# Two streams become three in a decoder kernel: attention and MLP on different pairs, mask strips, fp32 output products

**Profiler page.** One profiled execution on the slowest core, in us unless ns is written; L12 is line 12 of the kernel. 1 busy time (PEld: TensorE's weight loads), 2 busy tenths in 40 slices (PEclk: granted clock), 3 DMA queues, 4 the chain that ended last, 5 costly groups with the idle time before them and its releaser, 6 DMA issues.

```text
span 1525.0 us, 45658 instructions
## 1 busy us (share of the span) xinstructions
PE 1418.9 (93%) x17339; PEld 1210.7 (79%) x17339; DVE 1031.2 (68%) x2389; ACT 781.3 (51%) x1882; POOL 383.5 (25%) x564
## 2 busy tenths in 40 slices
PE   1689999999999999999999999999999999999966
PEld 1667888978888797878888787888888888888845
DVE  3336867677686767677676767768676776858654
ACT  3054646556464644646464555636455464646422
POOL 3012231322323232232223113222312322232300
PEclk9899999999999999999999999999999999999998
DMA  8100000000000000000000000000000000000000
GB/s 221 30 15 17 2 16 10 9 17 2 24 2 23 4 9 17 2 25 2 23 3 9 17 5 21 2 24 2 9 18 9 17 2 24 2 10 2 9 2 8
DMA packets 41704, 25.26 MB, mean 17 GB/s; under 512 B 24221, under 2 KB 40129, under 8 KB 41537
## 3 DMA queue, kind: packets, MB, share of 16 engines
q1 hardware_dynamic: 40928, 22.04, 5.4%
q0 software_dynamic: 608, 0.54, 0.2%
HBM read 18.38 MB, written 4.19 MB: 15 GB/s over the span
## 4 chain that ended last, share of the span: by engine, by line
issue 63%; POOL 20%; PE 11%; DVE 2%; DMA 1%; ACT 1%; POOLq 1%; SPq 0%; DVEq 0%; ACTq 0%
POOL probs L489 7%; PE bank L1244 3%; POOL rstd_t L495 3%; POOL xres L507 3%; POOL k L514 2%; POOL k L522 1%; POOL xres L485 1%; PE bank L1662 1%; POOL rstd_t L477 1%; PE bank L1466 1%; PE bank L1264 1%; PE bank L1384 1%; DMA brow<-in_L_xattn_mlp_b_dram 1%; PE bank L1426 1%; DMA wq<-in_L_xattn_q_w_dram 1%
## 5 line engine op out<-in xcount | busy, mean ns | idle before, releaser
L489 POOL TENSOR_TENSOR probs<-probs,rec 128x512 f32<-128x512 f32 x128 | 133.1, 1040 | 370.3 <-DVE rec L868 369.1
L495 POOL TENSOR_TENSOR rstd_t<-vare,minus_half 128x1 f32<-128x1 f32 x96 | 54.1, 564 | 663.9 <-DVE vare L832 663.9
L939 DVE TENSOR_REDUCE nmax_t<-bank 128x4 f32<-128x512 f32 x256 | 161.8, 685 | 87.3 <-PE bank L1426 85.1
L676 ACT ACTIVATE pts<-bank,key_add 128x512 f32<-128x512 f32 x256 | 154.9, 688 | 73.6 <-PE bank L1456 73.6
L619 ACT ACTIVATE probs<-bank,nmax_t 128x128 f32<-128x128 f32 x512 | 146.4, 383 | 16.1 <-DVE nmax_t L861 16.1
L954 DVE RECIPROCAL recT<-bank 128x256 f32<-128x256 f32 x64 | 112.5, 1757 | 30.9 <-PE bank L1466 29.7
L627 ACT ACTIVATE pts_t<-bank 128x512 f32<-128x512 f32 x128 | 76.8, 600 | 61.5 <-PE bank L1333 60.1
L861 DVE TENSOR_REDUCE nmax_t<-bank 128x4 f32<-128x512 f32 x128 | 86.2, 685 | 21.1 <-PE bank L1324 21.1
L866 DVE TENSOR_REDUCE sum<-probs 128x4 f32<-128x512 f32 x128 | 86.8, 678 | 19.6 <-ACT probs L619 19.6
L593 ACT ACTIVATE k<-bank 128x512 f32<-128x512 f32 x64 | 38.2, 597 | 103.9 <-PE bank L1264 103.4
L987 DVE CAST g_hi<-g_f 128x512 fp32r<-128x512 f32 x64 | 32.9, 514 | 79.1 <-PE bank L1244 53.6
(11 more groups left out here) (205 smaller groups left out, 4265.3 us busy)
## 6 DMA issues: line engine op xcount, KB each, us to landing
x_in<-in_x_dram SPq DMA_DIRECT2D x16, 256.0 KB, 3.5
out_dram<-xres SPq DMA_DIRECT2D x32, 128.0 KB, 1.7
c_in<-in_ctx_dram SPq DMA_DIRECT2D x16, 192.0 KB, 3.1
stage<-in_L_xattn_mlp_w_dram SPq DMA_DIRECT2D x2, 1024.0 KB, 6.5
c_in<-in_ctx_dram SPq DMA_DIRECT2D x16, 64.0 KB, 3.2
stage<-in_L_xattn_Wq_dram SPq DMA_DIRECT2D x1, 1024.0 KB, 15.5
stage<-in_L_xattn_Wo_dram SPq DMA_DIRECT2D x8, 128.0 KB, 13.3
m_in<-in_mask_BxS_bf_dram SPq DMA_DIRECT2D x64, 16.0 KB, 6.2
```

The lines of the kernel that those rows point to most:

```text
L489: nc.gpsimd.tensor_tensor(probs0[:, g % 3], probs0[:, g % 3], rec0[:, g % 4, :].unsqueeze(2).to_broadcast([P, 4, T]), ALU.mult) \
L495: nc.gpsimd.tensor_tensor(rstd_t[:, b:b + 1], vare[:, b:b + 1], minus_half[:, b:b + 1], ALU.pow) \
L676: nc.scalar.activation(pts[:, s].rearrange("p h q -> p (h q)"), bank("sT", 4 * u + s)[:], ACT.Exp, bias=key_add[:, u // 2, u % 2:u % 2 + 1 ...
L939: nc.vector.tensor_reduce(nmax_t[:, :, s, :, 0], bank("s", 4 * u + s)[:].rearrange("p (t r k) -> p t r k", t=T1, r=2), AX, ALU.max, negate ...
```

**Old kernel.**

| | before |
|---|---|
| median of three runs | 1524.73 us |
| profiled execution: time, span | 1526.72 us, 1525.0 us |
| TensorE busy | 1418.9 us (93%), 17339 instructions |
| TensorE weight load busy | 1210.7 us (79%) |
| VectorE busy | 1031.2 us (68%), 2389 instructions |
| ScalarE busy | 781.3 us (51%), 1882 instructions |
| GpSimd busy | 383.5 us (25%), 564 instructions |
| mean granted clock of TensorE | 0.989 |

**Task.**

```python
def _L0_xattn_ref(x, context, Wq, Wk, Wv, Wo, bo, gamma, beta):
    h = _layernorm(x, gamma, beta)
    Q, K, V = h @ Wq, context @ Wk, context @ Wv          # 16 heads of 64
    attn = softmax(einsum('bihd,bjhd->bhij', Q, K)) * scale
    return x + (attn @ V) @ Wo + bo

def _decoder_block(x, enc, tgt_mask, enc_mask, ...):
    h = _layernorm(x, ln1_w, ln1_b)
    q, k, v = h @ qkv_w + qkv_b                           # 16 heads of 16
    attn = einsum('bhtd,bhsd->bhts', q, k) * scale
    attn = where(causal, -inf, attn); attn = where(tgt_mask, -inf, attn)
    x = x + (softmax(attn) @ v) @ proj_w + proj_b
    h = _layernorm(x, ln2_w, ln2_b)
    q, k, v = h @ q_w + q_b, enc @ k_w + k_b, enc @ v_w + v_b
    attn = where(enc_mask, -inf, einsum('bhtd,bhsd->bhts', q, k) * scale)
    x = x + (softmax(attn) @ v) @ out_w + out_b
    h = _layernorm(x, ln3_w, ln3_b)
    return x + gelu(h @ mlp1_w + mlp1_b) @ mlp2_w + mlp2_b
```

**Modification.** The MLP leaves stream B and becomes stream C, which works on pair h = i - 1, with its own residual tile, statistics and layer norm tiles; a turn interleaves pairs h, i and j = h, h+1, h+2. There are two turns to fill and two to drain, and 14 with all three streams. Orders of all engines and the bank table are new. The identity times mask products become four products on strips of 32 rows; the causal mask is put on by products of 32-row strips with 32-column blocks, in the plain and in the turned scores. Queries go from PSUM straight to the two head halves on VectorE, keys on ScalarE; the intermediate tiles and GpSimd's key split are gone. The output products of the later attentions take float32 operands unsplit. Addition of NaN to rows with all keys masked ("poison") is dropped.

```diff
...
-        PRE, MORE, LAST = range(3)
+        PRE0, PRE1, MORE, LAST1, LAST2 = range(5)
+        ALIVE = {PRE0: ("A",), PRE1: ("AB", "A"), MORE: ("ABC", "ABC"), LAST1: ("BC", "ABC"), LAST2: ("C", "BC", "ABC")}
...
-            turn(None, 0, PRE)
-            with nc.Fori(0, TURNS - 1, engines=(act.engine,), hint_back_edge=True) as i:
-                turn(i, i + 1, MORE)
-            turn(TURNS - 1, None, LAST)
+            turn(None, None, 0, PRE0)
+            turn(None, 0, 1, PRE1)
+            with nc.Fori(1, TURNS - 1, engines=(act.engine,), hint_back_edge=True) as i:
+                turn(i - 1, i, i + 1, MORE)
+            turn(TURNS - 2, TURNS - 1, None, LAST1)
+            turn(TURNS - 1, None, None, LAST2)
...
+                for p in range(2):
+                    for t in range(T1):
+                        k = nc.scalar.activation(k1[:, p, t, b * T:(b + 1) * T], bank("k1", b)[:, t * T:(t + 1) * T], ACT.Identity,
+                                                 scale=halves[:, p:p + 1], bias=half_bias[:, 1, t, p:p + 1])
                 k.then_inc(S["k1_done"], 1)
...
             def split_queries(i, u):
-                dve.wait_ge(S["q_full"], at("q_full", i, u + 1))
+                dve.wait_ge(S["q_ready"], at("q_ready", i, u + 1))
+                src = bank("q2" if u >= 2 else "q1", u % 2)
                 for p in range(2):
-                    q = nc.vector.tensor_scalar(q1[:, u % 2, p], qf[:], halves[:, p:p + 1], None, ALU.mult)
+                    for t in range(T1):
+                        q = nc.vector.tensor_scalar(q1[:, u % 2, p, t, :], src[:, t * T:(t + 1) * T], halves_q[:, p:p + 1],
+                                                    half_bias[:, 2 * (u // 2), t, p:p + 1], ALU.mult, ALU.add)
                 q.then_inc(S["q_split"], 1)
...
             def scale_out(i, u):
...
-                nc.vector.tensor_tensor(outT[:], bank("pv", u)[:, 0:D], recT[:], ALU.mult).then_inc(S["mu"], 1)
-            def outT_low(i, u):
-                dve.wait_ge(S["oh"], at("oh", i, u + 1))
-                nc.vector.tensor_tensor(o1T_l[:].rearrange("p t c -> p (t c)"), outT[:],
-                                        o1T_h[:].rearrange("p t c -> p (t c)"), ALU.subtract).then_inc(S["ol"], 1)
+                nc.vector.tensor_tensor(recT[:, u % 2], bank("pv", u)[:, 0:D], recT[:, u % 2], ALU.mult) \
+                    .then_inc(S["mu"], 1)
...
+            def causal_blocks(name, u, turned):
+                for c in range(4):
+                    for s in range(4):
+                        r = slice(32 * s, 32 * s + 32)
+                        nc.tensor.matmul(heads(name, 4 * u + s)[:, :, 32 * c:32 * c + 32], pick[r, turned, c],
+                                         tri[r, turned:turned + 1].to_broadcast([32, 4, 32]),
+                                         start=(turned == 1 and c == 0), stop=False)
             def scores(i, u, mode):
...
                 for s in range(4):
-                    nc.tensor.matmul(heads("s", 4 * u + s), identb[:], mask_add[:, att, b:b + 1, :].to_broadcast([P, 4, T]),
+                    r = slice(32 * s, 32 * s + 32)
+                    nc.tensor.matmul(heads("s", 4 * u + s), lead[r], mask_add[r, att, b:b + 1, :].to_broadcast([32, 4, T]),
                                      start=True, stop=False)
+                if att == 0:
+                    causal_blocks("s", u, 0)
...
             def scores_turned(i, u, mode):
...
                 if att == 0:
-                    for s in range(4):
-                        nc.tensor.matmul(heads("sT", 4 * u + s), identb[:], causalT[:, None, :].to_broadcast([P, 4, T]),
-                                         start=True, stop=False)
+                    causal_blocks("sT", u, 1)
...
             def attended(i, u, mode):
-                free("pr", u, mode)
-                pe.wait_ge(S["ol"], at("ol", i, u + 1))
-                product(bank("pr", u)[:, 0:D], a_tiles((o1T_h, o1T_l), T1, 0, T),
-                        w_tiles("mid", T1, MIDCOL["ou" if u >= 2 else "pr"], D)).then_inc(S["pr"], 1)
+                free("pr", u, mode, ("mu", u + 1))
+                pe.wait_ge(S["mu"], at("mu", i, u + 1))
+                for t in range(T1):
+                    m = nc.tensor.matmul(bank("pr", u)[:, 0:D], recT[:, u % 2, t * T:(t + 1) * T], wpo[:, u // 2, t, :],
+                                         start=(t == 0), stop=(t == T1 - 1))
+                m.then_inc(S["pr"], 1)
...
```

More of the change, by code:

```diff
@@ new lines, in decoder_kernel @@
+        use("up", 0, 4, "gelu", 2, "C")
+        use("up", 1, 2, "gelu", 4, "C")
+        use("up", 2, 7, "gelu", 6, "C")
+        use("mT", 0, 1, "aug", 1, "B")
+        use("up", 3, 4, "gelu", 8, "C")
+        use("dn", 0, 5, "res3", 1, "C")
+        use("dn", 1, 2, "res3", 2, "C")
+        use("q1", 1, 7, "q_split", 2, "B")
+        use("x0T", 0, 3, "x0_lo", 1, "A")
+        use("sT", 0, 6, "ex", 1, "B")
+        use("sT", 1, 7, "ex", 2, "B")
+        use("sT", 2, 1, "ex", 3, "B")
+        use("sT", 3, 4, "ex", 4, "B")
@@ new lines, in decoder_kernel @@
+        use("k1", 1, 0, "k1_done", 2, "B")
+        use("s", 4, 7, "nmax", 5, "B")
+        use("s", 5, 6, "nmax", 6, "B")
+        use("s", 6, 3, "nmax", 7, "B")
+        use("s", 7, 0, "nmax", 8, "B")
+        use("q0", 0, 1, "q0_done", 1, "A")
+        use("sm", 0, 4, "iv", 1, "B")
+        use("q0", 1, 6, "q0_done", 2, "A")
+        use("pv", 0, 1, "mu", 1, "B")
+        use("mT", 1, 7, "aug", 2, "B")
+        use("s0", 0, 2, "exp0", 1, "A")
+        use("s0", 1, 3, "exp0", 2, "A")
+        use("pr", 0, 5, "res", 1, "B")
@@ new lines, in decoder_kernel @@
+        use("k0", 3, 4, "k0_done", 4, "A")
+        use("q0", 3, 6, "q0_done", 4, "A")
+        use("pv0", 0, 3, "ol0", 1, "A")
+        use("pt0", 1, 7, "pts0", 2, "A")
+        use("mT", 2, 0, "aug", 3, "B")
+        use("pt0", 2, 5, "pts0", 3, "A")
+        use("s0", 4, 6, "exp0", 5, "A")
+        use("s0", 5, 1, "exp0", 6, "A")
+        use("pv0", 1, 2, "ol0", 2, "A")
+        use("pv", 1, 0, "mu", 2, "B")
+        use("sT", 8, 3, "ex", 9, "B")
+        use("sT", 9, 4, "ex", 10, "B")
+        use("sT", 10, 7, "ex", 11, "B")
@@ new lines, in decoder_kernel @@
+        use("s", 13, 2, "nmax", 14, "B")
+        use("s", 14, 1, "nmax", 15, "B")
+        use("s", 15, 7, "nmax", 16, "B")
+        use("pt0", 6, 0, "pts0", 7, "A")
+        use("pv0", 4, 2, "ol0", 5, "A")
+        use("pv0", 5, 4, "ol0", 6, "A")
+        use("pt0", 7, 1, "pts0", 8, "A")
+        use("mT", 3, 7, "aug", 4, "B")
+        use("v0", 3, 3, "v0_done", 4, "A")
+        use("sT", 12, 5, "ex", 13, "B")
+        use("sT", 13, 0, "ex", 14, "B")
+        use("sT", 14, 1, "ex", 15, "B")
+        use("sT", 15, 7, "ex", 16, "B")
@@ L378, in raw, with is_first @@
             return v, [(v, w.rearrange("(k p) n -> p k n", p=P))]
+        def is_first(pair):
+            return isinstance(pair, int) and pair == 0
         SCALED = dict(wq="g0", up="g3")
@@ L427, in _ @@
             load_rows(1)
-            with nc.Fori(2, TURNS, engines=(sp.engine,), hint_back_edge=True) as t:
+            rows_read(1)
+            masks_read(0)
+            load_rows(2)
+            load_masks(1)
+            with nc.Fori(3, TURNS, engines=(sp.engine,), hint_back_edge=True) as t:
                 rows_read(t - 1)
@@ L432, in _ @@
                 load_masks(t - 1)
-                store_turn(t - 2)
+                store_turn(t - 3)
             masks_read(TURNS - 2)
             load_masks(TURNS - 1)
-            store_turn(TURNS - 2)
-            store_turn(TURNS - 1)
-            sp.wait_ge(S["y_stored"], at("y_stored", TURNS, 0))
+            for h in range(TURNS - 3, TURNS):
+                store_turn(h)
+            sp.wait_ge(S["y_stored"], at("y_stored", TURNS - 1, 32))
         @block.gpsimd
@@ new lines, in bias3, with turn @@
+            def bias3(h, b):
+                pool.wait_ge(S["xhat3"], at("xhat3", h, b + 1))
+                nc.gpsimd.tensor_tensor(xres3[:, b, :], xres3[:, b, :], brow[:, 3, :], ALU.add).then_inc(S["xb3"], 1)
+            def turn(h, i, j, mode):
+                if "B" in ALIVE[mode][0]:
+                    bias(i, 1, 0)
+                    rstd(i, 1, 0)
+                if "C" in ALIVE[mode][0]:
+                    rstd3(h, 0)
+                if "A" in ALIVE[mode][0]:
+                    bias0(j, 0)
+                if "B" in ALIVE[mode][0]:
+                    bias(i, 1, 1)
+                    rstd(i, 1, 1)
+                if "C" in ALIVE[mode][0]:
+                    rstd3(h, 1)
+                    bias3(h, 0)
+                    bias3(h, 1)
+                if "A" in ALIVE[mode][0]:
+                    bias0(j, 1)
@@ L615, in exps0 @@
                 act.wait_ge(S["nmax0"], at("nmax0", j, g + 1))
+                if g == 0 and not is_first(j) and not is_first(j - 1):
+                    act.wait_ge(S["dn"], at("dn", j - 2, 5))
                 if g >= 3:
@@ L664, in keep_keys2 @@
```

(117 more changed lines are left out.)

1055 lines of the change are left out of this document (480 added, 575 removed).

**After the run.** The kernel now needs 3.0% less time.

The changed kernel takes 1478.24 us, median of four runs (1475.82 to 1481.94), against 1524.06 us before: ratio 0.9698, 95% interval 0.9669 to 0.9726, so 46 us or 3.0% faster. The forecast was 1464 us with a range of 1435 to 1495.

A forecast was written before the change was run, and what follows sets the result against it. TensorE, busy 93% of the span, was taken to bound the kernel: 1525 - 41 (TensorE's work) - 8 (filling and draining) - 11 (idle) + 2 (set-up) = 1467 us. Likeliest was 1464 us, range 1435 to 1495.

The forecast's parts named there:

- Masks: Ahead of plain and turned scores: four strips take 0.28 us instead of 0.96, saving 44 us; causal blocks save 7 us.
- Float32 output products: Output products of the later attentions: two fp32 ones take 0.87 us against 0.72 for six split, costing 10 us.
- Idle time in the middle turns: TensorE's idle 2.2 us a middle turn, some 33 us in all, falls by a third, 11 us.
- Filling and draining: First mixed turn lacks MLP work, next to last has it where TensorE had idled: 8 us gained.
- Set-up: Set-up costs about 2 us more for the mask pieces.

**Why the prediction was right in the outcome, and what its terms measured.**

**The outcome.** A faster kernel, 1464 us with a range of 1435 to 1495, was forecast; 1478.24 us was measured, against 1524.06. The main cause is the mask products: whole 128-row products of the identity with a mask became products on strips of 32 rows, which run side by side. With only the mask strips and causal blocks put on the kernel before, it took 1478.4 us, the time of the whole change; with only these taken out of the kernel after, it took 1541.4 us, 17 us slower than before. They are worth 47 us in two streams and 63 us in three. The time follows because TensorE bounds the kernel: it is busy 97.9% of a long stretch in the middle of the kernel before, 98.6% after.

**Masks: right in kind, too small.** The prediction took 51 us off: 44 for the strips, by an estimate of 0.28 us for four, and 7 for the causal blocks, by the 34 ns a record of float32 strip products. In the trace after, four strips take 0.21 us in place of 0.96, and sixteen blocks 0.22 to 0.23 us, which is 14 ns each. That gives 64 x 0.75 = 48 and 32 x 0.96 - 64 x 0.22 = 17, together 65 us by the products' own distances; TensorE's busy time fell by 61 us when the masks alone were changed in two streams, and was 66 us higher when they alone were put back in three. The Trainium skill, page "TensorEngine Tiling (Array Packing)", section "Overview", gives up to four times for a contraction of 32 rows or less. The traces agree: whole mask products start 0.22 us apart, and four strips take 0.21 us together. The rest of the 0.96 us is the 0.09 us of going over to strips behind them, which the strips only move ahead of themselves.

**Float32 output products: right for the kernel before, too small for the new kernel.** The forecast was 0.15 us more for each of 64 groups, 10 us. Put alone on the kernel before, they did that: a group behind strips took 0.97 us instead of 0.83, and TensorE was busy 7.7 us longer. In the kernel after, a group takes 0.94 to 1.06 us, since its orders set three of a turn's four groups next to products on part of the array, on one side or both, where only two stood behind such products. What this costs the kernel depends on the rest: alone 4 to 5 us, with the first turn of both streams beginning 5 us earlier, and 27 us on top of the strips. There TensorE had 17 us more work and also idled 3.39 us of a turn instead of 2.73, partly in waits to which the trace names no engine; why the work grew by more than the products' own price, and what those waits are for, stays open. The Trainium skill, page "FP8 and Floating Point Precision", section "TensorE Precision Notes", says that a true float32 product goes through the array four times. The traces are near that: before the change four records of two float32 products of 256 columns took 0.86 us (743.24 to 744.10), 0.43 a product, where one float32r product of that size took 0.12.

**Idle time in the middle turns: right, and the better part of what three streams do.** A third of 2.2 us a turn was to go; 1.85 us became 1.15. The stronger comparison is with two streams at the same work: strips and float32 products in two streams took 1505.0 us, the whole change 27 us less. TensorE's busy time is the same within 2.2 us, and its idle time is 25.8 us longer without the third stream, its orders, the direct queries and keys and the dropping of the NaN term. Which of these does it wasn't settled: the direct queries and keys put on the two-stream order made the kernel slower, 1542.5 us in its shortest execution, and its orders would have had to be made anew.

**Filling and draining: the step that failed.** The prediction counted 8 us gained, as the MLP would be missing from the first mixed turn and would fill idle time in the next to last. By starts of turns, the first mixed turn (one with more than one stream) took 79.4 us, only 4.8 less than a full one of 84.14, though it lacks 11 us of MLP products. The two last turns took 101.8 us where the one before took 85.2, 16.6 us more. That is 12 us lost where 8 were to be gained; some 6 us of it came back ahead of the first mixed turn, which began at 115.39 us instead of 121.42.

Where the 16.6 us of the drain come from: the MLP alone at the very end takes as long as before, 24.1 us and 23.8 from the last output product. The rest is the later attentions. From the turn's start to the second turned scores it took 34.7 us where it took 25.4; from there to the last output product 43.0 where it took 36.1. Leaving out 64 of TensorE's 96 MLP products in that turn didn't help: the kernel took 1478.4 us, no less. The timelines point to the fixed orders. VectorE's timeline in the kernel after, next to last turn (start, us, line, operation, out and in; in brackets the idle time before):

```profile
1384.58 2.49 DVE L956 TENSOR_REDUCE nmax_t<-bank 128x4 f32<-128x512 f32 x4 [1.13 <-PE bank L1498]
1387.54 0.43 DVE L1002 CAST g_hi<-g_f 128x512 fp32r<-128x512 f32 x1 [0.47 <-ACT g_f L719]
1388.00 0.69 DVE L1006 TENSOR_TENSOR g_lo<-g_f,g_hi 128x512 fp32r<-128x512 f32 x1
1388.68 0.43 DVE L1002 CAST g_hi<-g_f 128x512 fp32r<-128x512 f32 x1
1389.14 0.69 DVE L1006 TENSOR_TENSOR g_lo<-g_f,g_hi 128x512 fp32r<-128x512 f32 x1
1389.75 0.87 DVE L963 SCALAR_TENSOR_TENSOR q<-bank,halves,q 128x256 f32<-128x256 f32 x2
```

and in the last turn of the kernel before:

```profile
1450.41 2.49 DVE L939 TENSOR_REDUCE nmax_t<-bank 128x4 f32<-128x512 f32 x4 [0.95 <-PE bank L1426]
1453.49 0.88 DVE L946 SCALAR_TENSOR_TENSOR q<-bank,halves,q 128x256 f32<-128x256 f32 x2 [0.59 <-PE bank L1435]
```

Between the row maxima and the step that lets the turned scores start, four steps of the MLP now stand in VectorE's order; from start to start it is 5.2 us in place of 3.1. TensorE's own list likewise has the four parts of the MLP's down product, which wait for such steps, ahead of the same scores or the next ones. With two streams running out, nothing else fills such waits. The order that leaves TensorE 1.15 us idle in a full turn is dear in the drain. That the orders, and no other thing, make up the 9.3 us of the first half is read from the timelines; it wasn't tried with another order.

Part of it is the clock; how much was not measured. Its mean over the two last turns was 0.83, and 0.90 over the last turn before. In the kernel after it was granted at 1.00 until about 1415 us and at 0.59 from 1415 to 1436 us, after 20 us in which TensorE was busy 14.92, so a good part of that stretch ran at the lower level of 1.2 GHz, where one group of 32 records of values by probabilities took 1.93 us instead of 1.08. In the last turn of the kernel before the clock was at 0.97 from 1460 to 1490 us, with TensorE busy 19.84 of 30. With the 64 products left out it was lower still, 0.77 over the two last turns, so work left out in a drain may be paid back in clock; one profiled execution of each kernel doesn't show that the one brought the other.

**Set-up: wrong in sign, small.** Two us more were forecast for the pieces of the masks; the first transposes of the context began 1.8 us earlier, at 64.49 instead of 66.26 us.

**The sum.** Forecast from 1525: masks -51, output products +10, ends -8, idle -11, set-up +2, which is 1467 us; why 1464 and not 1467 was called likeliest isn't said. The traces, by starts of turns: all before the first mixed turn -6.0, fifteen mixed turns -61.1, of which the first is 4.8 less than a full one, and drain +16.6, together -50.5 us. By TensorE's time: its work fell 46 us where 41 was forecast, since the masks gave more and the output products took some of it back; its idle time, ends and set-up included, fell 4 us where 17 was forecast. The middle turns gave their 11 us, so what leaves the time above the forecast is filling and draining. That the total came out within 14 us is in part luck: the masks gave 10 to 14 us more than forecast, and filling and draining, with the turn of the first stream alone, lost 7.6 us where 8 were to be gained.

**What to carry to other kernels.**

Where an engine is busy 98% of a loop, count its work by distances from start to start, part by part, and try the cheap part alone: here the mask products changed alone, with every order kept, brought as much as the whole change that also rewrote the orders of all engines. A deeper pipeline pays through idle time in the loop and is paid for once in filling and draining; with 16 turns a drain longer by 17 us eats 1 us a turn, so that part of the sum has to be read from the chains of the last turns, not from the engine's idle share there. Parts of a change needn't add up: the same float32 products cost 4 us in one kernel and 27 us in another. And price an instruction among the neighbours that it will have: two float32 products took 0.86 us among whole products, 0.97 behind strips and 1.07 between them.

**What the runs showed of the hardware.**

- Sixteen bfloat16 products of 32 rows by 128 columns, on the four strips in turn, take 0.22 to 0.23 us from the start of the first to the start of what follows, 14 ns each on average; sixteen float32 products on strips (32 records) take 1.10 us, 34 ns a record. The Trainium skill, page "TensorE: Matmul & The Clock Gate", section "Wait — 56ns, not 53.3ns?", has starts of matmuls never closer than about 25 ns. For strips side by side that doesn't hold here: the average is below it.
- Going over from whole products to products on 32-row strips cost 0.09 us on top of the usual distance (0.31 instead of 0.22 us behind a whole mask product, before).
- Products left out of a thinly used stretch gave nothing back: with 64 products fewer the kernel took 1478.4 us beside 1478.2, and the mean granted clock of the two last turns was 0.77 beside 0.83.
